# Batch 1 turned into feature rows by DMA, its sums taken early, and the side work of the first stage dealt anew

**Profiler page.** The page is one execution under the profiler, slowest core; times in us unless marked ns, Lnnn a source line. Parts: engine busy times, 40 slices in busy tenths (PEclk is TensorE's granted clock), DMA queues, the critical chain, the costliest instruction groups (busy, mean ns, idle before and its releaser), DMA issues.

```text
span 724.9 us, 10881 instructions
## 1 busy us (share of the span) xinstructions
PE 704.6 (97%) x3506; PEld 327.2 (45%) x3506; DVE 539.7 (74%) x943; ACT 398.0 (55%) x655; POOL 12.9 (2%) x27
## 2 busy tenths in 40 slices
PE   3899999999999999999999999999999999999997
PEld 3444454444444445545544444444444444444443
DVE  6677697888998875786776677686777668997644
ACT  5658784989856756647656355453636442421111
POOL 0014000000000000000000000000000000000000
PEclk9999999999999999999999999999999999999999
DMA  8923045311253130222121211202120335401102
GB/s 293 348 98 57 20 142 175 132 43 30 88 172 90 60 87 12 77 58 58 58 70 49 58 30 57 58 30 58 59 59 29 108 124 184 165 1 58 58 29 87
DMA packets 31605, 62.81 MB, mean 87 GB/s; under 512 B 4896, under 2 KB 5120, under 8 KB 31136
## 3 DMA queue, kind: packets, MB, share of 16 engines
q1 hardware_dynamic: 29744, 56.44, 24.0%
q0 software_dynamic: 1824, 5.91, 2.7%
HBM read 53.24 MB, written 9.09 MB: 86 GB/s over the span
## 4 chain that ended last, share of the span: by engine, by line
PE 91%; DVE 3%; DMA 2%; issue 1%; ACT 1%; SPq 1%; DVEq 0%; ACTq 0%
PE ps L1242 29%; PE ps L1244 28%; PE ps L1243 28%; PE ps L1408 2%; DMA codes<-in_attn_codes 1%; PE ps L1297 1%; PE ps L1451 1%; DMA ident<-in_eye 1%; DVE suma L926 1%; PE ps L1300 1%; DVE reg_a L823 1%; DVE reg_c L1117 1%; PE ps L1327 0%; PE ps L1254 0%; DVE reg_d L1065 0%
## 5 line engine op out<-in xcount | busy, mean ns | idle before, releaser
L585 ACT ACTIVATE term<-codes,tbias 128x512 f32<-128x512 int32 x290 | 190.5, 715 | 10.3 <-DVE suma L926 7.3
L1242 PE MATMUL ps<-reg_b,reg_c 128*128 (+1 forms) x448 | 169.8, 379 | 0.0
L1243 PE MATMUL ps<-reg_b,reg_c 128*128 (+1 forms) x448 | 169.8, 379 | 0.0
L1244 PE MATMUL ps<-reg_b,reg_c 128*128 (+1 forms) x448 | 169.8, 379 | 0.0
L926 DVE SCALAR_TENSOR_TENSOR suma<-term,suma 128x512 f32<-128x512 f32 x174 | 119.3, 686 | 16.9 <-ACT term L585 13.4
L1143 DVE SCALAR_TENSOR_TENSOR reg_d<-ps,reg_d 128x512 f32<-128x512 f32 x56 | 38.6, 690 | 94.5 <-PE ps L1244 82.3
L733 ACT ACTIVATE reg_d<-reg_d 128x512 f16<-128x512 f32 x56 | 35.4, 632 | 113.9 <-DVE reg_d L1143 113.9
L1242 PE MATMUL ps<-reg_c,reg_d 128*128 128x512 f16 x224 | 85.1, 380 | 0.0
L1243 PE MATMUL ps<-reg_c,reg_d 128*128 128x512 f16 x224 | 84.9, 379 | 0.0
L1244 PE MATMUL ps<-reg_c,reg_d 128*128 128x512 f16 x224 | 84.9, 379 | 0.0
L729 ACT ACTIVATE reg_d<-ps 128x512 f32<-128x512 f32 x56 | 33.3, 594 | 77.3 <-PE ps L1244 77.2
(11 more groups left out here) (185 smaller groups left out, 883.2 us busy)
## 6 DMA issues: line engine op xcount, KB each, us to landing
codes<-in_unit_codes SPq DMA_DIRECT2D x42, 256.0 KB, 2.7
scl<-in_unit_scales SPq DMA_DIRECT2D x84, 128.0 KB, 3.0
reg_b<-in_w SPq DMA_DIRECT2D x7, 1024.0 KB, 5.2
codes<-in_attn_codes SPq DMA_DIRECT2D x16, 256.0 KB, 2.8
m_store<-reg_c POOLq DMA_DIRECT2D x2, 2048.0 KB, 8.5
reg_c<-in_w SPq DMA_DIRECT2D x4, 768.0 KB, 9.3
reg_c<-in_x SPq DMA_DIRECT2D x2, 1024.0 KB, 14.2
reg_b<-in_x SPq DMA_DIRECT2D x3, 512.0 KB, 6.2
```

The costliest lines, as they stand in the source:

```text
L585: nc.scalar.activation(term[:, e, :], codes_k, ACT.Relu, bias=tbias[:, ws, e:e + 1], scale=NF4_TERMS[e][0] * (WS if ws else 1.0)).then_inc ...
L1242: mm(dst, stationary(0), moving(0), start=first, stop=False)
L1243: mm(dst, stationary(0), moving(1), start=False, stop=False)
L1244: return mm(dst, stationary(1), moving(0), start=False, stop=last)
```

**Timings so far.**

| | before |
|---|---|
| median of three runs, us | 726.15 |
| profiled execution, us | 726.55 |
| its span, us | 724.9 |
| TensorE matmul busy, us (share) | 704.6 (97%) |
| VectorE busy, us (share) | 539.7 (74%) |
| ScalarE busy, us (share) | 398.0 (55%) |
| DMA moved, MB | 62.81 |

**Reference program.**

```python
xn = _layernorm(x)                                   # (2, 1024, 512)
# branch 1: NF4 weights (16 levels, scales by 64) with rank-16 LoRA
attn = (q + k + v) / 3; x1 = xn + lin_lora(attn, W3)
h = silu(lin_lora(x1, Wg)) * lin_lora(x1, Wu)        # 512 -> 1792
s = x1 + lin_lora(h, Wd)
# branch 2: two of three experts, chosen by the first token of each batch
ratio = mean(|xn[:, 307:]|) / (mean(|xn[:, :307]|) + 1e-8)
scores = softmax(concat([xn, ratio]) @ gate_w + gate_b)
top_val, top_idx = top_k(scores, 2); top_val /= sum(top_val) + 1e-8
moe = sum_i top_val[..., i] * (act_j(xn @ w1[j] + b1[j]) @ w2[j] + b2[j])   # j = top_idx[:, 0, i]
out = x + s * silu(moe)                              # act: tanh, gelu, silu
```

**Change tried.** Batch 1's tokens are split into float16 halves while tokens are still on the partitions, and 16 DMA transposes of 128x512 put them into `xnT`; batch 1's sums of absolute values come from the raw tokens in the first pass of the experts; small dependent chains on VectorE get a step of the side work between their links; b1 of all experts is loaded at the head; the activation's table is asked for by a one-column activation; the strengths get a PSUM bank of their own; the steps are dealt anew.

```diff
+        token_halves = [reg_c[:, 4096 + i * D:4096 + (i + 1) * D] if i < 4 else reg_c[:, 10240 + (i - 4) * D:10240 + (i - 3) * D] for i in range(HALF)]
+        token16 = [t.bitcast(F16).rearrange("p (h d) -> p h d", h=2) for t in token_halves]
...
-                for k, n in steps[:seen + 1]:
+                for k, n in steps[:seen + 1 if seen else 0]:
...
-        SLOT_STEPS = [0, 0, 0, 0, 0, 0, 0, 0, 0, 1, 1, 0, 1, 2, 2, 2,
-                      1, 1, 0, 0, 1, 3, 3, 3, 3, 3, 1, 2, 2, 3, 2, 3,
-                      1, 0, 0, 2, 3, 3, 3, 3, 0, 2, 4, 1, 4, 4, 4, 4,
-                      1, 2, 0, 2, 3, 3, 3, 3, 3, 3, 3, 3, 3, 3, 3, 3,
-                      5, 5, 4, 4, 1,
-                      3, 3, 3, 3, 3, 3, 3, 3, 3, 3, 3, 3, 3, 3, 3, 0]
+        SLOT_STEPS = [0, 0, 0, 0, 0, 0, 1, 1, 0, 2, 2, 1, 2, 2, 2, 2,
+                      3, 2, 1, 3, 3, 3, 3, 3, 3, 3, 2, 1, 3, 3, 3, 2,
+                      3, 1, 1, 3, 3, 3, 3, 3, 1, 4, 3, 2, 3, 3, 3, 3,
+                      3, 3, 1, 3, 3, 3, 3, 3, 3, 2, 2, 2, 3, 3, 3, 3,
+                      4, 4, 4, 4, 1,
+                      2, 2, 2, 2, 2, 2, 2, 2, 2, 2, 2, 2, 1, 1, 1, 0]
...
             load_all_w1()
+            sp.dma_start(b1t[:, :, :], b1.rearrange("e p k -> p e k")).then_inc(b1_in, 16)
...
-            load_b1(j, 0)
...
             load_w(j, 1, 0)
-            load_b1(j, 1)
             load_w(j, 1, 1)
+            for t in range(HALF, NST):
+                sp.wait_ge(token_lo, t - HALF + 1)
+                for h in range(2):
+                    sp.dma_start_transpose(xnT[:, h, :, t * P:(t + 1) * P], token16[t - HALF][:, h, :]).then_inc(
+                        turned_first if t == HALF else turned, 16)
             load_codes(4)
+            load_codes(5)
...
+            def half_high(i):
+                act.wait_ge(xn_ready, HALF + i + 1)
+                nc.scalar.activation(token16[i][:, 0, :], token_tile(HALF + i), ACT.Copy).then_inc(token_hi, 1)
...
                     with act.If(j == expert):
-                        act.wait_ge(b1_in[slot], 16 * b + 16)
+                        nc.scalar.activation(warm[:, :], epst[:, :], func)
+                        if n == 0:
+                            act.wait_ge(b1_in, 16)
...
-                            if n == 0 and t in (4, 5):
-                                factor_high(t - 4)
-                            if n == 1 and t % 2:
-                                token_high(HALF + (t + 1) // 2)
+                            if n == 0 and t < 2:
+                                factor_high(t)
+                            if n == 0 and t == 4:
+                                absolute_raw(HALF)
+                                absolute_raw(HALF + 1)
...
                     if n == 0:
-                        act.wait_ge(hmix_ready, 2 * KT)
-                        if s >= ACT_BUFS:
-                            act.wait_ge(abs_done, HALF + s - ACT_BUFS + 1)
-                        absolute(HALF + s, act32[:, s % ACT_BUFS, :])
-                        if s == 4:
-                            token_high(HALF)
-                    if n == 1 and s in (1, 3, 5):
-                        token_high(HALF + 4 + (s + 1) // 2)
+                        half_high(s)
...
             def link(ins):
                 linked[0] += 1
                 ins.then_inc(rt_step, 1)
+                if between[0]:
+                    between[0]()
                 vec.wait_ge(rt_step, linked[0])
...
             token_low(0)
+            abs_sums(0)
             normalise(4)
-            normalise(5)
             first_logits(0)
-            abs_sums(0)
...
             for k in range(KT):
                 first_w_low(j, k)
+            normalise(5)
             normalise(6)
...
+            def half_low(i):
+                vec.wait_ge(token_hi, i + 1)
+                vector.tensor_tensor(token16[i][:, 1, :], token_tile(HALF + i), token16[i][:, 0, :], ALU.subtract).then_inc(token_lo, 1)
...
+                    steps = waiting(16 * n + t)
+                    if n == 1 and t == 1:
+                        filled(steps, first_logits, 1)
+                        filled(steps, choose, 1)
...
                     if n == 0 and s == 0:
-                        coefficients(0)
-                        reciprocals(3, HALF, NST)
-                    if n == 0:
-                        normalise(HALF + s)
-                        if s == 5:
-                            token_low(HALF)
+                        normalising(coefficients, 0)
+                    if n == 0 and s:
+                        half_low(s - 1)
+                    if n == 0 and s == 3:
+                        abs_sums(1)
...
-            pe.wait_ge(eye_in, 16)
             def transpose(t):
+                if t == 0:
+                    pe.wait_ge(eye_in, 16)
...
             transpose(4)
-            busy(16)
+            busy(34)
...
-                    if n == 1 and t % 2 == 0:
-                        transpose(HALF + 1 + t // 2)
...
-                    if n == 0 and s == 3:
-                        transpose(HALF)
-                    if n == 1 and s in (0, 2, 4):
-                        transpose(HALF + 5 + s // 2)
-                    if n == 1 and 1 <= s < 6:
-                        router(HALF + s + 2)
+                    if n == 0 and s == 2 * SPC - 1:
+                        strengths(1)
+                        router(HALF)
+                    if n == 1 and s < HALF - 1:
+                        pe.wait_ge(idx_ready, 4)
+                        router(HALF + s + 1)
```

More of the change, by code:

```diff
@@ L200, in build @@
         idx = sb("idx", [1, 8], I32)
-        b1t = sb("b1t", [P, 2, KT], F32)
+        b1t = sb("b1t", [P, E, KT], F32)
         warm = sb("warm", [P, 1], F32)
@@ L206, in build @@
         ABA, ABA2, UBA, GATE, UP, DOWN = 5, 6, 6, 0, 1, 2
+        UNUSED_BANKS = (6, 7)
         C_BANKS, X1_BANKS = (4, 5, 0, 1), (2, 3, 4, 5)
-        ROUTER, STRENGTH, IDLE_BANK = 4, 128, 7
-        FIRST_TOKEN_BANKS = (0, 1, 2, 3, 5, 6, 7, 5)
+        ROUTER, STRENGTH, IDLE_BANK = 4, 6, 7
+        TOKEN_BANKS = (0, 1, 2, 3, 5, 6, 7, 5)
         def aba_bank(n, k):
@@ L219, in token_bank @@
         def token_bank(t):
-            return FIRST_TOKEN_BANKS[t] if t < HALF else 6 + t % 2
+            return TOKEN_BANKS[t]
         x_in = [sem(f"x_in{q}") for q in range(len(X_LOADS))]
@@ L243, in build @@
         xt_lo = sem("xt_lo")
+        token_hi = sem("token_hi")
+        token_lo = sem("token_lo")
+        turned_first = sem("turned_first")
+        turned = sem("turned")
         gw_ready = sem("gw_ready")
@@ L259, in build @@
         w_ready = [sem(f"w{w + 1}_ready") for w in range(2)]
-        b1_in = [sem(f"b1_in{r}") for r in range(2)]
+        b1_in = sem("b1_in")
         b2_in = sem("b2_in")
@@ L420, in expert @@
                 return sp.value_load(idx[0:1, n:n + 1], min_val=0, max_val=E - 1)
-            def load_b1(j, n):
-                sp.wait_ge(w_ready[0], n + 1)
-                sp.dma_start(b1t[:, n % 2, :], b1[bass.ds(j, 1), :, :].rearrange("a p k -> p (a k)")).then_inc(b1_in[n % 2], 16)
             def load_all_w1():
@@ L461, in _ @@
             load_w(j, 1, 0)
-            load_b1(j, 1)
             load_w(j, 1, 1)
+            for t in range(HALF, NST):
[3 more added lines that the diff above has]
+                        turned_first if t == HALF else turned, 16)
             load_codes(4)
+            load_codes(5)
             j = expert(2)
             load_w(j, 2, 0)
-            load_b1(j, 2)
             load_w(j, 2, 1)
-            load_codes(5)
             load_codes(6)
-            j = expert(3)
-            load_w(j, 3, 0)
-            load_b1(j, 3)
             load_codes(7)
@@ L476, in _ @@
             load_codes(8)
+            j = expert(3)
+            load_w(j, 3, 0)
+            load_codes(9)
+            load_codes(10)
             load_w(j, 3, 1)
-            for p in (9, 10, 11):
-                load_codes(p)
+            load_codes(11)
             load_scales_o(2)
@@ L565, in stds @@
                 nc.scalar.activation(std[:, t0:t1], mv[:, t0:t1, 1], ACT.Sqrt, bias=epst[:, 0:1]).then_inc(std_ready, 1)
-            def absolute(t, scratch):
-                act.wait_ge(xn_ready, t + 1)
-                nc.scalar.activation(scratch, token_tile(t), ACT.Abs, accum_out=absum[:, t:t + 1]).then_inc(abs_done, 1)
             def absolute_raw(t):
                 act.wait_ge(stats_ready, t + 1)
-                if t >= NTERM:
-                    act.wait_ge(abs_done, t - NTERM + 1)
-                nc.scalar.activation(term[:, t % NTERM, :], token_tile(t), ACT.Abs, bias=mv[:, t, 0:1], scale=-1.0,
+                if t < HALF:
+                    if t >= NTERM:
+                        act.wait_ge(abs_done, t - NTERM + 1)
+                    unused = term[:, t % NTERM, :]
+                else:
+                    act.wait_ge(abs_done, t - 1)
+                    unused = ps[:, UNUSED_BANKS[t % 2], :]
```

(149 more changed lines are left out.)

**Outcome.** Change in run time: +0.93%.

The changed kernel takes 732.36 us, the median of four runs (732.06 to 733.15), against 725.59 us of the kernel before in the same comparison: a ratio of 1.0093 with a 95% interval of 1.0076 to 1.0111. It is slower, by about 6.8 us; the two profiled spans, 731.5 and 724.9 us, differ by 6.6 us.

The account below looks back on a forecast made before the run. TensorE was taken to set the time from 40 us on, with missing time in the first 115 us. 726.15 - 2.7 - 2.2 - 3.4 - 1.0 + 0.7 = 717.5 us, range 713.5 to 722.5.

Parts of the forecast that it names:

- The stop of 2.73 us in the first pass and the low clock behind it: Before expert 0's fifth first-layer tile: removing ScalarE's waits saves 2.7 us, and about eleven matmuls at half clock 2.2 more.
- The transposes of batch 1 leave TensorE: 32 transposes leave TensorE's stream; one tile's four take 0.43 us, so eight tiles give 3.4 us.
- The waits of the small chains of batch 1: TensorE's waits for the strengths (0.7 us) and the router (0.5 us) shrink, giving about 1 us.
- The 34 fillers: 18 fillers beyond the earlier 16 cost 1.9 to 3.8 us, partly given back by earlier sums; 0.7 us net loss.
- VectorE has room for the steps dealt earlier: VectorE has 37.01 us of work even from 160 to 200 us, so earlier dealing should not make it the limit.
- The rival to the other side, sixteen slow DMA transposes: One queue, 52 to 94 us: they fit at 2.6 us each; at 4 us TensorE stands 22 us, 740 us total; slower 0.09.

**Why the prediction was wrong.**

The forecast was 717.5 us, 713.5 to 722.5, with 0.86 on faster; measured were 732.36 us, slower by 0.93%.

**The main cause.** The new table of steps, which deals the weight conversion to TensorE's tiles, gives the side engines (VectorE and ScalarE) more of it early: 36 instead of 21 steps by the end of tile 23. TensorE runs in program order, and between its tiles stand small LoRA products that may start only when VectorE has merged an earlier piece of the weights; with the dense table these merges come after TensorE is there. It stops 3.56 us before tile 24 and 3.07 us before tile 56, and with the low clock behind each these cost 4.8 and 5.7 us. With the old table alone put back the kernel took 720.27 us instead of 732.36. The Trainium skill, page "PSUM — Partial Sum Buffer", section "Engine vs sequencer instructions", states that matmuls start and complete in program order; the trace agrees, since with the earlier piece's product moved to another PSUM bank the one before tile 24 no longer had to wait, the tiles behind it went on at once, and the kernel took 726.93 us (ten runs, five near 725 and five near 729).

The place of the merges in the table explains only a part. For the stop before tile 24 both tables put the merge two slots ahead of its product (slots 21 and 23; before, 27 and 29), and TensorE needs some 8 us for tiles 21 to 23. What grew is how late VectorE is there: the merge began 10.7 us after its tile had started (96.72 and 86.04), against 5.9 before (110.69 and 104.78). For the stop before tile 56 the distance shrank as well, from two slots to one (54 and 55; before, 61 and 63), and the merge began 7.6 us after its tile instead of 5.9, where tiles 54 and 55 take 5.2 us.

**The second cause.** Eight normalisations of 0.54 us stand between the links of the coefficients' chain, which ScalarE's copies wait for. From its first link to the coefficients it takes 5.1 us instead of 2.5, and with the new table it starts 2.3 us later than with the old one (54.40 against 52.09), since more side steps precede it. TensorE stopped 3.72 us before tile 12, 5.0 us with the low clock. Taken out alone this gained nothing (733.0 us), because TensorE then stood 5.24 instead of 3.56 us before tile 24; taken out together with the table it gained 1.5 us (720.27 to 718.80).

Point by point:

- *The stop of 2.73 us in the first pass and the low clock behind it, 4.9 us, go away.* Right in kind: the stretch from 37.5 to 41.4 us runs at the full clock, and from tile 0 to tile 6 the changed kernel wins 4.5 us. The low clock was put too high, at 2.2 us: tiles 4 and 5 took 7.2 us from start to start (36.64 to 43.82) in the kernel before, and 5.6 in the one after (34.34 to 39.93), which makes 1.6.
- *The transposes of batch 1 leave TensorE, 3.4 us.* Right in kind, a little less in size: 32 spare transposes put back cost 3.0 us.
- *The waits of the small chains of batch 1, about 1 us.* They are gone: PE waits for neither the strengths nor the router.
- *The 34 fillers* (products whose results nothing uses) *cost 0.7 us on balance.* From the first filler to the first tile it was 5.7 us instead of 3.7, and the fillers began 1.4 us earlier. The first tile started 0.57 us later in the profiled runs; but that start lay anywhere from 21.48 to 23.25 us among seven profiled runs of kernels with the same setup, so the size is not settled.
- *VectorE has room for the steps dealt earlier, since TensorE never stopped even where VectorE works 37.01 of 40 us.* **This is the step that failed.** It judged by busy shares, and took TensorE's need for VectorE to be that of its own tiles. It left out ScalarE, for whose terms VectorE stood 0.83 and 2.22 us right behind the first stop, and the LoRA products, whose wait depends on when one given merge is done and not on an average. In the kernel with the old table and the unfilled chain VectorE works 37.11 us from 160 to 200 and TensorE never stops there; in the changed one it works 35.06 and TensorE stops. So the new stops were put at nothing. The forecast had also looked for missing time only in the first 115 us, and the third stop begins at 187 us.
- *The chains filled with other work* were given no cost at all, though each link's successor waits for the filler.
- *The rival to the other side, sixteen slow DMA transposes.* It named the wrong danger. The forecast let them start near 52 us and said that they fit at 2.6 us each; they started at 60.6 us, since the first low half came behind the coefficients' chain on VectorE (59.84 to 60.53), but held their queue for only 1.47 us each, to about 84 us. The 2.5 us (median) is the time from one's issue to its landing, and the next is issued meanwhile.

The sum of the gains was nearly right: with the table and the filled chain undone, and all else as changed, the kernel takes 718.80 us, 7.8 us less than before, where the forecast had 8.6. What it lacked was a term for the new stops, 13.6 us (732.36 - 718.80); in the timelines the three add up to 15.5 us, of which the changed kernel wins back 1.4 from tile 60 to tile 80.

Open: the releaser of the third stop is inferred, as the profile does not name it. VectorE's sixteenth merge ends at 189.85 us and the product starts at 189.96; and with fewer steps dealt to slots 48 to 63 (24 instead of 43) the stop vanished and the kernel took 727.36 us.

**What to carry to other kernels.**

Where side work is dealt into the slots of an engine that runs in program order, check each pair of producer and consumer: how many slots lie between the step that frees a buffer or completes a merge and the instruction of the main engine that waits for it, and how late the side engines are there. The distance alone is not enough: two slots held with the merge 5.9 us behind its tile, and not with 10.7. Busy shares don't show it. Fill a dependent chain only with work shorter than the gap between its links, or only where nothing waits for the chain's end. And undo suspects together as well as alone: the first of two stops in a row looks harmless when it is taken out by itself.

**What the runs showed of the hardware that was not expected.**

A DMA transpose of a 128x512 float16 tile from SBUF to SBUF landed 2.5 us (median, 3.6 at most) after its issue, but held the issuing queue for 1.27 us (median; 1.80 at most), so sixteen of them kept the next codes from being issued until 84.1 us. Stops of TensorE of 2.73 us (before), 3.07, 3.56 and 3.72 us (after) were each followed by a stretch at the low clock; the stop of 2.51 us in the kernel with the normalisations moved behind the coefficients' chain was not, and tile 13 came 2.60 us after tile 12. Removing a stop can therefore give more than its idle time: with the late slots thinned, 5.0 us for one of 3.07.
